# A graph-attention layer whose prologue queues are put in another order, with the first x group in halves and a third score buffer for tile 2

### What is the reference?

```python
def layer(x, adj, Wq, Wk, Wv):
    h = jnp.maximum(_layernorm(x, axis=-1), 0.0)
    q, k, v = h @ Wq.T, h @ Wk.T, h @ Wv.T
    mask = adj.T
    scores = jnp.where(mask, q @ k.T, -1e30)
    attn = jnp.where(mask, softmax(scores, axis=1), 0.0)
    return x + attn @ v
```

### Which lines change?

It moves work between places in the queues. In the loads, Wq goes first and Wk goes on ScalarE's queue, ahead of x; the first group of x is loaded, transposed and split in two halves of 256 rows. In round g of the loop, ScalarE takes the hi part of v of group g-1 first and VectorE makes h's lo part after the masks and after the batch of reciprocal deviations. The batches and group statistics sit in other rounds. Tile 2 has a score buffer of its own, and two of its masks and lo splits change places. The transposes through DMA go hi, lo, hi, lo. The matrix work is the same.

```diff
-    BATCH_AT = {0: 3, 2: 4, 4: 5}
+    BATCH_AT = {0: 2, 1: 3, 2: 4, 4: 5}
     BUSY_BEFORE_WEIGHTS = 10
     BUSY_BEFORE_G = 10
-    ACT_CHUNKS = 1
+    HALF = 2
...
-        score = [sb(f"score{i}", [P, N], F32) for i in range(2)]
+        score_bufs = [sb(f"score{i}", [P, N], F32) for i in range(3)]
...
-        g_ps = [ps(f"g_ps{i}", [P, BANK]) for i in range(KC)]
+        g_ps = ps("g_ps", [P, KC, BANK])
...
+        def score(i, par):
+
+            return score_bufs[2 if is_tile(i, EARLY) else par]
+
+        def xT_half(half):
+
+            return xT_ps[:, half, :].rearrange("p (k q) -> p k q", k=KC)
...
-                turn_hi(i, par, 0)
-                for g in range(1, PIECES):
+                for g in range(PIECES):
                     turn_hi(i, par, g)
-                    turn_lo(i, par, g - 1)
-                turn_lo(i, par, PIECES - 1)
...
-            load_x(0)
-            for w_sb, w, loaded in ((wq, Wq, wqk_loaded), (wk, Wk, wqk_loaded), (wv, Wv, wv_loaded)):
-                sp.dma_start(w_sb[:, :, :], w.rearrange("(c p) d -> p c d", p=P)).then_inc(loaded, 16)
+            sp.dma_start(wq[:, :, :], Wq.rearrange("(c p) d -> p c d", p=P)).then_inc(wq_loaded, 16)
+            for first, loaded in ((0, x_half_loaded), (HALF, x_loaded[0])):
+                sp.dma_start(x_in[:, first:first + HALF, :], x_chunks[:, first:first + HALF, :]).then_inc(loaded, 16)
+            sp.dma_start(wv[:, :, :], Wv.rearrange("(c p) d -> p c d", p=P)).then_inc(wv_loaded, 16)
             load_x(1)
             load_x(2)
             load_edges(0, 0)
...
+            pool.wait_ge(rstd_ready, len(BATCHES))
...
+            act.dma_start(wk[:, :, :], Wk.rearrange("(c p) d -> p c d", p=P)).then_inc(wk_loaded, 16)
             act.preload_act_table(ACT.Sqrt)
             act.wait_ge(consts_ready, 1)
-            batch_std(0)
-            normalise(0, 0, ACT_CHUNKS)
-
             act.wait_ge(a_ps_ready, 1)
             act.activation(squares[:, :, :].rearrange("p k d -> p (k d)"), a_ps[:, :], ACT.Square,
                            accum_out=a_sumsq[:, 0:1]).then_inc(a_sumsq_ready, 1)
-            act.wait_ge(xT_ready, 1)
-            hT_hi_of(0, 0)
+            batch_std(0)
             act.wait_ge(a_total_ready, 1)
             act.activation(a_norm[:, :], total_ps[:, 0:1], ACT.Sqrt, bias=squares_floor[:, 0:1],
                            scale=OPERAND_SCALE ** -2).then_inc(a_norm_ready, 1)
-            hT_hi_of(0, 1)
-            act.wait_ge(inv_a_ready, 1)
-            act.activation(a_hi[:, :, :].rearrange("p k d -> p (k d)"), a_ps[:, :], ACT.Copy,
-                           scale=inv_a_norm[:, 0:1]).then_inc(a_hi_ready, 1)
-
             act.wait_ge(wv_loaded, 16)
             act.wait_ge(a_sumsq_ready, 1)
             for k in range(KC):
@@ -443,6 +447,15 @@
             act.wait_ge(wv_sumsq_ready, 1)
             act.activation(wv_norm[:, :], wv_sumsq[:, :], ACT.Sqrt, bias=squares_floor[:, 0:1],
                            scale=OPERAND_SCALE ** -2).then_inc(wv_norm_ready, 1)
+            act.wait_ge(inv_a_ready, 1)
+            act.activation(a_hi[:, :, :].rearrange("p k d -> p (k d)"), a_ps[:, :], ACT.Copy,
+                           scale=inv_a_norm[:, 0:1]).then_inc(a_hi_ready, 1)
+            normalise(0, HALF, HALF + 1)
+            for half, turned_x in enumerate((xT_half_ready, xT_ready)):
+                act.wait_ge(turned_x, 1)
+                cols = slice(half * HALF * P, (half + 1) * HALF * P)
+                act.activation(hT_hi[:, :, cols], xT_half(half), ACT.Relu).then_inc(hT_hi_ready, 1)
...
             for g in range(XGROUPS):
-                if g < XGROUPS - 1:
-                    group_hT_hi(g + 1)
-                if g == 0:
-                    batch_std(2)
+                if g > 0:
+                    v_hi_of(g - 1)
                 if g in BATCH_AT:
                     batch_std(BATCH_AT[g])
                 if g == 4:
                     act.preload_act_table(ACT.Exp)
+                if g < XGROUPS - 1:
+                    group_hT_hi(g + 1)
                 if g < XGROUPS - 2:
                     normalise(g + 2)
-                if g == XGROUPS - 1:
-                    act.wait_ge(v_ready, LATE_V)
-                    probabilities(0, 0, 0, 2)
-                v_hi_of(g)
+            act.wait_ge(v_ready, LATE_V)
+            probabilities(0, 0, 0, 2)
+            v_hi_of(XGROUPS - 1)
             probabilities(0, 0, 2)
             probabilities(1, 1)
...
             def mask(i, par, j):
 
                 dve.wait_ge(bias_ready, biases_made(i, j))
-                wait_lo(dve, i - 2, j)
+                if not is_tile(i, EARLY):
+                    wait_lo(dve, i - 2, j)
                 if j:
                     dve.wait_ge(scores_masked, pieces_masked(i, j))
                 wait_alone(dve, scores_ready, pieces_masked(i, j) + 1)
-                mask_and_max(par, slice(j * PIECE, (j + 1) * PIECE), score_ps[j % 2][:, :], j)
+                mask_and_max(i, par, slice(j * PIECE, (j + 1) * PIECE), score_ps[j % 2][:, :], j)
...
-                    for j in range(PIECES):
-                        mask(i, par, j)
-                        if j < 2:
-                            split_p_lo(0, 0, 2 + j, first_lo_ready)
+                    mask(i, par, 0)
+                    for j in range(2):
+                        mask(i, par, 1 + j)
+                        split_p_lo(0, 0, 2 + j, first_lo_ready)
+                    mask(i, par, 3)
...
+            def normalise_chunk(c):
+                dve.tensor_scalar(x_in[:, c, :], x_in[:, c, :], rstd[:, c:c + 1], shift_x[:, c:c + 1],
+                                  ALU.mult, ALU.add).then_inc(xn_dve_ready, 1)
+
+            def half_hT_lo(half, ready):
+                dve.wait_ge(hT_hi_ready, half + 1)
+                cols = slice(half * HALF * P, (half + 1) * HALF * P)
+                dve.scalar_tensor_tensor(hT_lo[:, :, cols], xT_half(half), 0.0, hT_hi[:, :, cols],
+                                         ALU.max, ALU.subtract).then_inc(ready, 1)
+
             group_stats(0)
             batch_rstd(0)
-            dve.wait_ge(rstd_ready, 1)
-            for c in range(ACT_CHUNKS, XG):
-                last = dve.tensor_scalar(x_in[:, c, :], x_in[:, c, :], rstd[:, c:c + 1], shift_x[:, c:c + 1],
-                                         ALU.mult, ALU.add)
-            last.then_inc(xn_rest_ready, 1)
             dve.wait_ge(a_norm_ready, 1)
             dve.reciprocal(inv_a_norm[:, :], a_norm[:, :]).then_inc(inv_a_ready, 1)
             dve.tensor_scalar(neg_a_norm[:, :], a_norm[:, :], -1.0, None, ALU.mult).then_inc(neg_a_ready, 1)
-            group_hT_lo(0)
+            dve.wait_ge(rstd_ready, 1)
+            normalise_chunk(0)
+            normalise_chunk(1)
+            normalise_chunk(3)
             dve.wait_ge(inv_a_ready, 1)
             dve.wait_ge(a_hi_ready, 1)
             dve.scalar_tensor_tensor(a_lo[:, :, :].rearrange("p k d -> p (k d)"), a_ps[:, :], inv_a_norm[:, 0:1],
                                      a_hi[:, :, :].rearrange("p k d -> p (k d)"),
                                      ALU.mult, ALU.subtract).then_inc(a_ready, 1)
+            half_hT_lo(0, hT_half_ready)
+            half_hT_lo(1, hT_ready)
             dve.wait_ge(wv_norm_ready, 1)
             step(dve.reciprocal(inv_wv_norm[:, :], wv_norm[:, :]))
             for k in range(KC):
                 last = dve.tensor_scalar(wv[:, k, :], wv[:, k, :], inv_wv_norm[:, k:k + 1], None, ALU.mult)
             last.then_inc(wv_scaled, 1)
+            split_first_g_lo(0)
             group_stats(1)
-            split_first_g_lo(0)
             batch_rstd(1)
             dve.wait_ge(wvT_hi_ready, 1)
...
             group_stats(2)
 
             for g in range(XGROUPS):
-                if g < XGROUPS - 1:
-                    group_hT_lo(g + 1)
-                if g == 0:
-                    batch_rstd(2)
-                    group_stats(3)
-                if g in BATCH_AT and g > 0:
-                    batch_rstd(BATCH_AT[g])
                 if g > LATE_V:
                     split_late_v_lo(g - 1)
                 for i in range(EARLY):
@@ -768,10 +790,12 @@
                         dve.wait_ge(scores_masked, EARLY * g + i + 1)
                         dve.tensor_scalar(exp_bias[:, i:i + 1], row_max[:, i, g:g + 1], neg_a_norm[:, 0:1],
                                           LOG_P_SCALE, ALU.mult, ALU.add).then_inc(exp_bias_ready, 1)
-                if g == 0:
+                if g in BATCH_AT:
                     batch_rstd(BATCH_AT[g])
-                if g + 4 < XGROUPS:
-                    group_stats(g + 4)
+                if g < XGROUPS - 1:
+                    group_hT_lo(g + 1)
+                for h in {0: (3, 4), 1: (5,), 2: (6,), 3: (7,)}.get(g, ()):
+                    group_stats(h)
             stages(dve, stage)
...
-                    if g == 0 and c >= ACT_CHUNKS:
-                        pe.wait_ge(xn_rest_ready, 1)
```

(67 more changed lines are left out.)

### What does the profiler show before the change?

How to read it: one execution, slowest core, us unless ns; L and a number is a source line. 1 busy time by engine, 2 the same in 40 slices (tenths; PEclk the granted TensorE clock), 3 DMA queues, 4 the chain that set the end, 5 groups by cost and what they waited for, 6 DMA issues and landing times.

```text
span 751.2 us, 12421 instructions
## 1 busy us (share of the span) xinstructions
PE 731.2 (97%) x4038; PEld 401.0 (53%) x4038; DVE 284.5 (38%) x650; ACT 473.0 (63%) x618; POOL 282.8 (38%) x152
## 2 busy tenths in 40 slices
PE   8896999999999999999999999999999999999997
PEld 6563555555555554555555555555555555555555
DVE  5774624332233333322243333232343333223343
ACT  4664784677755666776665666766665667756642
POOL 1451180444442334444432344444332444443320
PEclk9997999999999999999999999999999999999999
DMA  7210497867665667656655677656656776666655
GB/s 247 75 64 1 67 187 168 155 123 140 131 133 114 145 140 154 140 116 137 137 125 124 143 154 154 117 117 137 136 124 137 154 154 135 111 126 134 108 116 120
DMA packets 289225, 97.61 MB, mean 130 GB/s; under 512 B 272048, under 2 KB 285104, under 8 KB 289200
## 3 DMA queue, kind: packets, MB, share of 16 engines
q1 hardware_dynamic: 289200, 97.30, 61.2%
HBM read 25.95 MB, written 4.19 MB: 40 GB/s over the span
## 4 chain that ended last, share of the span: by engine, by line
PE 86%; issue 0%; DMA 0%; ACT 0%; DVE 0%; SPq 0%; DVEq 0%
PE score_ps L833 41%; PE acc_ps L872 28%; PE acc_ps L873 14%; PE g_ps L826 2%; PE acc_ps L869 1%; PE acc_ps L870 0%; DMA pT<-p_lo 0%; ACT score L465 0%; SPq L295 0%; ACT p_hi L472 0%; DVE attn_scaled L677 0%; DVE y L682 0%; DVE exp_bias L635 0%; DVE score L610 0%; DVE row_max L610 0%
## 5 line engine op out<-in xcount | busy, mean ns | idle before, releaser
L366 POOL TENSOR_TENSOR p_lo<-score,p_hi 128x1024 f16<-128x1024 f32 x120 | 255.7, 2131 | 379.4 <-ACT p_hi L472 377.3
L872 PE MATMUL acc_ps<-vv,pT 128*128 128x512 f16 x992 | 324.0, 379 | 0.0
L465 ACT ACTIVATE score<-score,exp_bias,a_norm 128x1024 f32<-128x1024 f32 x128 | 157.4, 1230 | 198.9 <-DVE exp_bias L635 196.6
L873 PE MATMUL acc_ps<-vv,pT 128*128 128x256 f16 x1024 | 279.1, 273 | 0.0
L872 PEld LDWEIGHTS acc_ps<-vv,pT 128*128 128x128 f16 x992 | 97.1, 98 | 117.1
L610 DVE CUSTOM_DVE_ANT_0 score<-score_ps,edge_bias 128x1024 f32<-128x1024 f32 (+1 forms) x32 | 38.0, 1190 | 309.6 <-PE score_ps L833 172.8
L833 PE MATMUL score_ps<-hT_hi,gT_hi 128*128 128x512 f16 x512 | 152.3, 379 | 1.3 <-DVE row_max L610 1.3
L833 PE MATMUL score_ps<-hT_hi,gT_lo 128*128 128x512 f16 x512 | 152.3, 379 | 0.0
L833 PE MATMUL score_ps<-hT_lo,gT_hi 128*128 128x512 f16 x512 | 152.3, 379 | 0.0
L610 DVE CUSTOM_DVE_ANT_0 score<-score_ps,edge_bias,row_max 128x1024 f32<-128x1024 f32 (+1 forms) x104 | 125.5, 1211 | 60.1 <-PE score_ps L833 52.0
L472 ACT ACTIVATE p_hi<-score 128x1024 f16<-128x1024 f32 x128 | 135.3, 1057 | 10.7 <-ACT score L465 8.2
(11 more groups left out here) (95 smaller groups left out, 322.6 us busy)
## 6 DMA issues: line engine op xcount, KB each, us to landing
edges<-in_adjT SPq DMA_DIRECT2D x32, 512.0 KB, 3.6
pT<-in_x SPq DMA_DIRECT2D x8, 512.0 KB, 6.9
x_res<-in_x SPq DMA_DIRECT2D x32, 128.0 KB, 2.1
out<-y SPq DMA_DIRECT2D x32, 128.0 KB, 2.1
pT<-p_hi SPq DMA_TRANSPOSE x128, 3.3
pT<-p_lo SPq DMA_TRANSPOSE x128, 3.3
p_hi<-in_Wq SPq DMA_DIRECT2D x1, 256.0 KB, 3.8
p_hi<-in_Wk SPq DMA_DIRECT2D x1, 256.0 KB, 5.7
```

Of the source, the lines that this page charges most:

```text
L366: pool.tensor_tensor(piece(p_lo, g), piece(score[par], g), piece(p_hi, g), ALU.subtract).then_inc(lo_ready, 1)
L465: act.activation(piece(score[par], g), piece(score[par], g), ACT.Exp, bias=exp_bias[:, par:par + 1], scale=a_norm[:, 0:1], accum_out=piece ...
L872: pe.matmul(acc(par), pT[:, par, 0, c, :], vv[:, c, :], start=(c == 0), stop=False)
L873: last = pe.matmul(acc(par)[:, 0:D], pT[:, par, 1, c, :], vv[:, c, 0:D], start=False, stop=(c == CHUNKS - 1))
```

### What were the times without the change?

| | |
|---|---|
| time, median of 3 runs | 753.22 us (751.18 to 755.8) |
| the profiled execution's own time | 753.07 us |
| its span in the trace | 751.2 us |
| TensorE (PE) busy | 731.2 us, 97% |
| ScalarE (ACT) busy | 473.0 us, 63% |
| VectorE (DVE) busy | 284.5 us, 38% |
| GpSimd (POOL) busy | 282.8 us, 38% |
| chain that ended last | PE 86% of the span |
| TensorE, in the 620 us from 120 to 740 us | 618.94 us busy, granted clock 1.00 |
| TensorE, in the last 11.2 us | 8.02 us busy |

### What was expected?

TensorE was taken as the bound, with only idle time and slow stretches before tile 2 to win. Waits of 10.6 us plus 3.5 us of clock, about 14, less 4 gave 10 us: 742.5 us predicted, range 737.5 to 748.

### What happened to the run time?

Change in run time: -1.2%.

The changed kernel takes 743.59 us (742.52 to 745.34, 4 runs) against 754.37 us of the kernel before beside it: a ratio of 0.9876, 95% interval 0.9848 to 0.9905, so 1.2% faster.

A forecast was written before the change was run, and what follows sets the result against it.

The forecast's parts named there:

- Main cause: Loop over x groups: v's lo part queued behind h's lo part on VectorE; freeing v first ends TensorE's 6.5 us wait.
- the 6.5 us: TensorE's wait in the loop for VectorE's lo part of v, claimed to be one of order and to go.
- ScalarE's read of v, 2.8 us: TensorE's 2.8 us wait in the loop for ScalarE to read v's accumulator, claimed to go once v is freed first.
- The clock given back: TensorE's clock fell around the loop's waits, costing about 1.25 + 1.4 + 0.8 = 3.5 us, which should come back.
- What the first rounds lose: First loop rounds: h's lo part 2 to 3 us later, another 1 us or so in the next two; 4 us off.
- The rival that the forecast named: h's lo part behind masks and batches stalls TensorE 2 us in eight rounds, clock low; about 757 us, no separate chance.
- Start, third score buffer, DMA transposes: Weights loaded before x gain about 1 us, absorbed by the first rounds' delay; score buffer and transpose order next to nothing.
- 14 - 4: Whole sum: about 14 us from waits and clock, less 4 us for the first rounds, gives 10 us.

### Why was the prediction right, and where its steps were not?

The forecast was 742.5 us with a range of 737.5 to 748; the time is 743.59 us.

**Main cause: right.** The forecast said that v's lo part stood behind h's lo part on VectorE, that TensorE waited 6.5 us for it in two rounds, and that freeing v first would end this. It is the cause of the gain. The kernel before with only that operation moved took 745.0 us against 752.6; the changed kernel with only that operation put back took 755.64 us, slower than the kernel before. In the chain before, TensorE transposed group g+1, ScalarE and VectorE split h, VectorE split v, and only then could TensorE overwrite the v accumulator: one after the other, 3.41 us idle in round 5 and 3.14 us in round 6. After the change v is split while TensorE makes the next scores.

**That the 6.5 us was a matter of that order alone: not quite.** With the one operation moved, 1.7 us of it stayed, in round 5. There ScalarE read v late, behind a normalising that had waited for the last batch of deviations, and VectorE had made that batch with operations stretched to 0.98 and 0.99 us. The changed kernel also puts this batch ahead of h and keeps GpSimd's next biases off it; from the scores of round 5 to tile 2 it needs 17.4 us, against 22.3 with the moved operation alone and 29.7 before. What holding GpSimd back there is worth by itself was not run. Putting the batch ahead without holding GpSimd back ended that wait too, but cost as much in round 4: 746.15 us, against 745.0.

**ScalarE's read of v, 2.8 us: gone, but nothing won by it.** From the scores of round 1 to those of round 5 the changed kernel takes 31.69 us and the kernel before took 30.48, since the new waits for h's lo part stand in the same rounds. With GpSimd's biases held back it is 26.83 us, and only then do these rounds gain.

**The clock given back: the mechanism right, both sides undersized.** TensorE's clock stood between its two levels (1.2 and 2.4 GHz) on average in the windows after idle stretches. Before the change, v of rounds 1, 5 and 6 took 4.28, 4.96 and 4.31 us in place of 2.78, together 5.2 us too much, where the forecast had 3.5: it priced the windows at 30, 60 and 65 us and left out the slow v of round 6, whose windows at 70 and 75 us stood at 0.84 and 0.81. After it one stretch of this kind is left: the scores of round 3 take 4.45 us in place of 2.76, right behind a wait of 2.33 us. The net is 5.2 - 1.7 = 3.5 us. The Trainium skill's "TensorE: Matmul & The Clock Gate", in Part 1, says that the activity gate was measured at half and at full rate only. The matmuls of v agree: pairs of them start 0.43 us apart in a slow stretch and 0.22 us apart else, and the 0.72 of a window is a mix.

**What the first rounds lose: right in direction, undersized, and for half of it with the wrong reason.** The forecast took 4 us off, for h's lo part standing behind masks, batches and two groups of statistics. It put the first lo part of h 2 to 3 us later; it ended at 26.61 us, not at 22.43, which is 4.2 us. It spoke of two groups of statistics standing together in the next two rounds; by the diff a pair (groups 3 and 4) stands only in round 0, where it delays the masks of round 1. New waits are 6.7 us and the new slow stretch 1.7 us, 8.4 us in all. Round 1 of the loop shows why: the two groups of statistics ended at about 30.0 us, 0.6 us after the scores of both tiles, but the batch behind the masks took 2.6 us where the same batch unhindered takes 1.1. The cause there is GpSimd, whose bias operations run beside the batch: two of the batch's operations took 0.90 and 0.99 us instead of 0.16 and 0.17. With those bias operations held back until h's lo part was done, the waits at the end of rounds 1 and 2 fell from 2.33 us each to 0.77 and 0.72 us, the slow stretch went, and the kernel took 739.91 us. The waits for h's lo part left then are 3.5 us in all, near the 4 us of the forecast. Changing the order of VectorE's work in those rounds instead, h's lo part ahead of the batch, left the time at 743.13 us, since ScalarE then read v late. The rival that the forecast named, a stall of 2 us in each of eight rounds with the clock kept low, came in part: the wait stands in four rounds, reaches 2.33 us in two, and slowed one. Its 757 us is not added up from terms there.

**Start, third score buffer, DMA transposes: no gain together, as forecast, but the start has a cost.** With only the loop's order changed the kernel took 741.98 us, no slower than the full change; the three were not run one by one. The product of the weights was ready 1.2 us sooner, at 8.3 us, but the transposes of the first group now stand behind it and a run of filler matmuls, and the loop begins at 17.29 us, not 16.85. That difference says little, as this moment lies between 16.25 and 17.29 us in the four traces with the new start and between 16.02 and 19.10 us in the four with the old. Steady is what follows: from the scores of round 0 to those of round 1 it takes 6.08 us before, 7.57 us with only the loop's order changed and 9.38 us with the full change. So of the 3.3 us lost there about 1.8 are the new start's, which normalises group 1 later. All behind the loop took 668.12 us before and 667.75 us after. The wait of 1.3 us for the first mask of tile 2 is unchanged.

**The sum.** By the two traces: waits of the loop 10.6 to 7.3 us (3.3), slow clock 3.5 us, transposes that ScalarE's normalising paced to 1.82 us in place of 1.04, twice before and once after (0.8): 7.6 us of the 7.8 us that the loop became shorter. The forecast's 14 - 4 came near the median's 10.8 us with both terms off, which is in part luck: the traces give 10.0 (waits) + 5.2 (clock) + 0.8 (transposes) = 16.0 us gained and 8.4 us lost, net 7.6 us.

### What carries over to other kernels?

When one accumulator is reused every round, put the operation that frees it first in the queue of the engine that does it, ahead of anything that waits for a later result of TensorE. Before a chain of tiny VectorE operations is put on the critical path, look at what GpSimd runs at that time: delaying GpSimd's slack work may be worth more than reordering VectorE (here 3.7 us against 0.5). A wait that goes away under a reordering has to be looked for on the next engine before it is counted as won.

### What did the runs show of the hardware?

- A VectorE operation of 0.16 or 0.17 us can take 0.9 to 1.6 us, until the running GpSimd operation ends, and a row of such operations against a row of GpSimd's pays once per operation: five took 5.5 us against 0.17 us each. Those hit were a `tensor_tensor` or `scalar_tensor_tensor` with both inputs in SBUF and a `tensor_scalar` of f32. Not hit were the reciprocals at 31.27 and 38.83 us (0.17 and 0.20 us), nor the masks, with one input in PSUM (0.75 us at 30.60 us), while GpSimd ran. The Trainium skill's "SBUF — State Buffer", in "SBUF: two separate sides", calls the pair of ports that the two engines share an exclusive lock, taken for a whole instruction by whichever starts first, and names VectorE operations with two SBUF inputs or in a two-port mode as those that need it; the ends at 32.57 and 33.60 us beside GpSimd's at 32.55 and 33.58 agree.
- An idle stretch of 2.33 us on TensorE was followed by a slow stretch in the scores of round 3, and one of the same length by none in the scores of round 2. What told them apart was not tried.
